# A two-layer decoder on one core: the recurrence over pairs of chunks, and the feed-forward's largest product from 16-bit integers

**Profiler page.** How to read it: one execution, slowest core, us unless ns; L and a number is a source line. 1 busy time by engine, 2 the same in 40 slices (tenths; PEclk the granted TensorE clock), 3 DMA queues, 4 the chain that set the end, 5 groups by cost and what they waited for, 6 DMA issues and landing times. The chain is left out here.

```text
span 5306.6 us, 41568 instructions
## 1 busy us (share of the span) xinstructions
PE 4252.6 (80%) x12881; PEld 2198.2 (41%) x12881; DVE 3682.6 (69%) x3922; ACT 1887.1 (36%) x2715; POOL 2806.0 (53%) x1604
## 2 busy tenths in 40 slices
PE   8997976699999059978827877877877768978886
PEld 6776864344444024433303333333333323434553
DVE  4554448422366856458849999999999976745776
ACT  1111114322344621047734444344443334323332
POOL 4445755000122411028869999999999962222221
PEclk9999997599999579988858999998999989989999
DMA  3422133322366955335462151151151124530000
GB/s 102 118 80 58 64 96 106 128 95 105 130 233 217 381 192 190 143 128 186 160 206 69 55 191 56 55 191 56 55 191 56 55 106 174 205 124 9 32 32 32
DMA packets 367256, 644.90 MB, mean 122 GB/s; under 512 B 67862, under 2 KB 153527, under 8 KB 354498
## 3 DMA queue, kind: packets, MB, share of 16 engines
q1 hardware_dynamic: 329986, 599.31, 32.5%
q10 hardware_dynamic: 37056, 43.00, 2.2%
HBM read 414.05 MB, written 228.16 MB: 121 GB/s over the span
## 5 line engine op out<-in xcount | busy, mean ns | idle before, releaser
L2022 PE MATMUL sc_yp<-sc_Z,sc_idn 128*128 128x512 f32 x2048 | 1045.9, 654 | 423.0 <-ACT sc_yo L1986 169.4
L1946 POOL TENSOR_TENSOR sc_X<-sc_Bm,sc_w 128x1024 f32<-128x1024 f32 x512 | 1190.8, 2359 | 13.3 <-issue 13.3
L2022 PEld LDWEIGHTS sc_yp<-sc_Z,sc_idn 128*128 128x128 f32 x2048 | 412.9, 208 | 1025.5 <-issue 748.5
L1968 ACT ACTIVATE sc_A<-sc_dt,keep_A 128x1024 f32<-128x1024 f32 x512 | 572.0, 1117 | 502.2 <-DVE sc_Z L2058 398.6
L1183 PE MATMUL ff_ps<-ffn_R 128*128 128x512 f32 x1536 | 665.6, 594 | 1.7 <-ACT ff_o L1220 0.9
L1204 PE MATMUL ff_ps<-ffn_downT,ffn_R 128*128 128x512 f32 x768 | 332.2, 595 | 192.7 <-DVE ffn_R L1377 192.5
L2058 DVE TENSOR_TENSOR sc_Z<-sc_A,sc_Cm 128x1024 f32<-128x1024 f32 x352 | 431.1, 1225 | 19.7 <-issue 7.6
L1183 PEld LDWEIGHTS ff_ps<-ffn_R 128*128 128x128 f32 x1536 | 290.7, 190 | 371.1 <-issue 355.6
L2053 DVE TENSOR_TENSOR_SCAN sc_A<-sc_A,sc_hc,sc_X 128x1024 f32<-128x1024 f32 x176 | 412.2, 2342 | 0.0
L2053 DVE TENSOR_TENSOR_SCAN sc_A<-sc_A,sc_X 128x1024 f32<-128x1024 f32 x176 | 401.4, 2281 | 15.6 <-POOL sc_X L1946 15.6
L1952 POOL TENSOR_TENSOR sc_Z<-sc_H,sc_Cm 128x1024 f32<-128x1024 f32 x160 | 376.4, 2352 | 36.4 <-DVE sc_H L2053 36.1
(11 more groups left out here) (344 smaller groups left out, 7459.4 us busy)
## 6 DMA issues: line engine op xcount, KB each, us to landing
sc_Bm<-d_xd SPq DMA_DIRECT2D x64, 512.0 KB, 12.5
sc_Cm<-d_xd SPq DMA_DIRECT2D x64, 512.0 KB, 13.5
ffn_gate_d<-ff_o SPq DMA_DIRECT2D x96, 256.0 KB, 2.3
ff_g<-ffn_gate_d SPq DMA_DIRECT2D x24, 1024.0 KB, 5.9
ffn_up_d<-ff_o SPq DMA_DIRECT2D x96, 256.0 KB, 6.1
ffn_g_d<-ff_z SPq DMA_DIRECT2D x24, 1024.0 KB, 6.2
ffn_R<-ffn_g_d SPq DMA_DIRECT2D x24, 1024.0 KB, 7.1
ffn_R<-ffn_up_d SPq DMA_DIRECT2D x24, 1024.0 KB, 9.5
```

The source lines that it names most:

```text
L1946: nc.gpsimd.tensor_tensor(X[:, k % RX], Bm[:, n], w[:, j % 2], ALU.mult).then_inc(db, 1)
L1968: nc.scalar.activation(A[:, k % 2], dt[:, j % 2], ACT.Exp, scale=keepA[:, n:n + 1]).then_inc(ex, 1)
L2022: last = nc.tensor.matmul(yp[:, e * TB:(e + 1) * TB], idn[:], Z[:, k % RZ, e * TB:(e + 1) * TB], start=(n == 0), stop=(n == NS - 1))
```

**Starting point.**

- Median of three runs: 5309.26 us (5306.51 to 5312.28)
- Profiled execution's own time: 5308.36 us
- Its span: 5306.6 us
- PE busy: 4252.6 us, 80%
- DVE busy: 3682.6 us, 69%
- POOL busy: 2806.0 us, 53%
- ACT busy: 1887.1 us, 36%
- Granted TensorE clock, mean: 0.905
- Recurrence's level matmuls, first to last start: 503.4 to 757.5 us
- Feed-forward projections, first to last start: 1041.2 to 1722.8 us
- Down product, first to last start: 1915.1 to 2247.7 us

**Reference program.**

```python
# first sublayer: recurrence, per channel d
def step(s, xt):
    s = jnp.einsum('bdn,dnm->bdm', s, A) + xt[..., None] * Bp
    y = jnp.einsum('bdn,dn->bd', s, Cp) + Dp * xt
    return (s, y)
...
# third sublayer: feed-forward, hidden size 1536
def act_qdq(x):                       # one scale for the whole tensor
    scale = jnp.maximum(jnp.max(jnp.abs(x)) / 32767, 1e-12)
    return jnp.clip(jnp.round(x / scale), -32768, 32767) * scale
x = act_qdq(x)
up = act_qdq(x @ lpbq_dequant(w_up).T)
gate = act_qdq(x @ lpbq_dequant(w_gate).T)
sig = fixed_qdq_u16(jax.nn.sigmoid(gate))
gate = act_qdq(gate * sig)
o = act_qdq(gate * up)                # needs max |gate * up| first
return o @ lpbq_dequant(w_down).T
```

**Patch.** The recurrence's scan works on pairs of chunks. A first step adds A-power times the even columns to the odd ones, levels 1 to 6 scan the odd columns only, and a last step adds to each even column the odd one before it. Every step has 128 columns or fewer; there are eight in place of seven. The first and the last use the same matrix, kept in a buffer of its own.

In the feed-forward, the pass for the largest product lets ScalarE write |scale · value| as 16-bit integers straight from the loaded tile, so the rounding turns of VectorE and GpSimd go; VectorE multiplies and reduces the integers and writes its products into PSUM. Gate turns take 3 or 4 up tiles each instead of 4, which leaves 8 up tiles after the last turn; the gated values' scale and five of ScalarE's gate turns fall between these. Loads of the first six turns start during the projections, three gated tiles still in SBUF are not loaded again, and the first down block is loaded and partly prepared before the pass ends. That block goes through the last rounding and the product in three pieces.

```diff
 # ssm_stage, TensorE
-                for l in range(LV):
+                for l in range(NS_):                      # NS_ = LV + 1 = 8
...
                         for g in range(GB):
-                            last = nc.tensor.matmul(kv[:, :, sh:], bd[:, u, (i * LV + l) % NL, g], sv[:, :, 0:NJ - sh], start=True, stop=True)
+                            if l == 0:
+                                kv, bm, sv = sums(u)[:, g], b0[:, u, i % 2, g], evens(u)[:, g]
+                            elif l < LV:
+                                sh = 1 << l - 1
+                                kv, bm, sv = sums(u)[:, g, :, sh:], bd[:, u, (i * (LV - 1) + l - 1) % NL, g], odds(u)[:, g, :, 0:NQ - sh]
+                            else:
+                                kv, bm, sv = sums(u)[:, g, :, 1:], b0[:, u, i % 2, g], odds(u)[:, g, :, 0:NQ - 1]
+                            last = nc.tensor.matmul(kv, bm, sv, start=True, stop=True)
 # ssm_stage, GpSimd
             inputs(0)
+            pairs(0)
             for i in range(NP):
-                for l in range(LV):
+                for l in range(1, LV):
...
+                if i + 1 < NP:
+                    pairs(i + 1)
 # ffn_stage, the turns of the gate chain
-                t = NG + PER * i
+                t = tiles(i)          # first(i) = NG + 4 * i - i // 3
 # ffn_stage, loads ahead
+                if i == 3:
+                    early_g2(0, NG)
...
+                if i == 12:
+                    early_up(0, NG)
+                    early_up(2, block_done(0))
...
+            for m in range(6, NT_):
+                sp.wait_ge(cmx, 1 + m - 4 + 1)
+                if not held(m):
+                    load_g2(m)
+                load_up(m)
+                if m == NT_ - 5:
+                    load_block(0)
 # ffn_stage, ScalarE
-                nc.scalar.activation(gc[:, i % NC_], gc[:, i % NC_], ACT.Abs, bias=magic[:]).then_inc(c2, 1)
+                nc.scalar.activation(whole(gate_at(m)), gate_at(m), ACT.Abs, scale=s2.mul).then_inc(c2, 1)
...
+            for q, t in enumerate(rest()):
+                keep_tile(t)
+                if q == 3:
+                    act.wait_ge(s2.ok, 2)
+                if q >= 3:
+                    abs_gate(q - 3)
+            act.wait_ge(us.ok, 2)
+            for m in range(NT_):
+                if m >= AHEAD:
+                    abs_gate(m)
+                abs_up(m)
+                if m == NT_ - 5:
+                    less_magic_block(0)
 # ffn_stage, GpSimd and VectorE
-                nc.gpsimd.tensor_scalar(zc[:, b], zc[:, b], us.mul, MAGIC, ALU.mult, ALU.add).then_inc(c3, 1)
-                nc.vector.tensor_scalar(gc[:, b], gc[:, b], s2.mul, MAGIC, ALU.mult, ALU.add).then_inc(c1, 1)
-                nc.vector.tensor_tensor_reduce(out=zc[:, b], in0=zc[:, b], in1=gc[:, b], scale=1.0, scalar=0.0, op0=ALU.mult, op1=ALU.max,
+                nc.vector.tensor_tensor_reduce(out=po[:, m % 2], in0=whole(up_at(m)), in1=whole(gate_at(m)), scale=1.0, scalar=0.0, op0=ALU.mult, op1=ALU.max,
                                                accum_out=amo[:, m:m + 1]).then_inc(cmx, 1)
...
+            os_.dve_column(nc, dve, amo[:])
+            product(0, 0)
+            os_.dve_part(nc, dve, None, unit[:, 1:2])
             dve.wait_ge(os_.ok, 2)
-            product(0)
-            round_o(0)
+            round_o(0, 0)
+            for p in range(1, NPC):
+                product(0, p)
+                round_o(0, p)
```

More of the change, by code:

```diff
@@ L13 @@
 BF16 = mybir.dt.bfloat16
+I16 = mybir.dt.int16
 B, L, D = 2, 2048, 512
@@ L518, in ssm_stage @@
     NL, NV = 4, 4
+    NS_ = LV + 1
+    NQ = NJ // 2
     with ExitStack() as ctx:
@@ L525, in ssm_stage @@
         bd = s.sb("bd", [P, 2, NL, GB, P])
+        b0 = s.sb("b0", [P, 2, 2, GB, P])
         tb = s.sb("tb", [P, 2, GB, P])
@@ L534, in ssm_stage @@
         loaded = [s.sem(f"loaded{v}") for v in range(NV)]
-        stored, bex, bdx, tbx, obx, rgd, vmm, sev, kmm, kad, ymm, yev = [
+        stored, bex, b0x, bdx, tbx, obx, rgd, vmm, sev, kmm, kad, ymm, yev = [
             [s.sem(f"{n}{u}") for u in range(2)] for n in
-            ("stored", "bex", "bdx", "tbx", "obx", "rgd", "vmm", "sev", "kmm", "kad", "ymm", "yev")]
+            ("stored", "bex", "b0x", "bdx", "tbx", "obx", "rgd", "vmm", "sev", "kmm", "kad", "ymm", "yev")]
         s.start()
@@ L544, in groups, with evens, odds, sums @@
             return slice((2 * i + u) * GB, (2 * i + u + 1) * GB)
+        def evens(u):
+            return S[:, u].rearrange("p g (b j q) -> p g b j q", b=B, q=2)[:, :, :, :, 0]
+        def odds(u):
+            return S[:, u].rearrange("p g (b j q) -> p g b j q", b=B, q=2)[:, :, :, :, 1]
+        def sums(u):
+            return psb[:, u, :, 0:CW // 2].rearrange("p g (b j) -> p g b j", b=B)
         @block.sync
@@ L570, in inputs, with pairs @@
                     expand(nc.gpsimd, be[:, u], keep["bk"][:, groups(i, u)], msk[:]).then_inc(bex[u], 1)
+            def pairs(i):
+                for u in range(2):
+                    pool.wait_ge(kmm[u], 1 + max(i - 1, 0) * NS_)
+                    expand(nc.gpsimd, b0[:, u, i % 2], keep["pw"][:, 0, groups(i, u)], msk[:]).then_inc(b0x[u], 1)
             def level(i, l):
+                k = i * (LV - 1) + l - 1 - NL
                 for u in range(2):
-                    pool.wait_ge(kmm[u], 1 + max(i * LV + l - NL + 1, 0))
-                    expand(nc.gpsimd, bd[:, u, (i * LV + l) % NL], keep["pw"][:, l, groups(i, u)], msk[:]).then_inc(bdx[u], 1)
+                    if k >= 0:
+                        pool.wait_ge(kmm[u], 1 + k // (LV - 1) * NS_ + k % (LV - 1) + 2)
+                    expand(nc.gpsimd, bd[:, u, (k + NL) % NL], keep["pw"][:, l, groups(i, u)], msk[:]).then_inc(bdx[u], 1)
             def kernels(i):
@@ L609, in _ @@
             for i in range(NP):
-                for l in range(LV):
+                for l in range(NS_):
                     for u in range(2):
-                        sh = 1 << l
                         dve.wait_ge(sev[u], 1 + i + 1)
[L614 to L617, removed]
+                        dve.wait_ge(kmm[u], 1 + i * NS_ + l + 1)
+                        dve.wait_ge(kad[u], 1 + i * NS_ + l)
+                        if l == LV:
+                            sv, kv = evens(u)[:, :, :, 1:], sums(u)[:, :, :, 1:]
+                        else:
+                            sh = 1 << l - 1 if l else 0
+                            sv, kv = odds(u)[:, :, :, sh:], sums(u)[:, :, :, sh:]
                         nc.vector.tensor_tensor(sv, sv, kv, ALU.add).then_inc(kad[u], 1)
@@ L649, in _ @@
                     last.then_inc(vmm[u], 1)
-                for l in range(LV):
+                for l in range(NS_):
                     for u in range(2):
-                        sh = 1 << l
-                        pe.wait_ge(bdx[u], 1 + i * LV + l + 1)
                         if l == 0:
+                            pe.wait_ge(b0x[u], 1 + i + 1)
                             pe.wait_ge(sev[u], 1 + i + 1)
-                        pe.wait_ge(kad[u], 1 + i * LV + l)
+                        elif l < LV:
+                            pe.wait_ge(bdx[u], 1 + i * (LV - 1) + l)
+                        pe.wait_ge(kad[u], 1 + i * NS_ + l)
                         for g in range(GB):
-                            sv = S[:, u, g].rearrange("p (b j) -> p b j", b=B)
-                            kv = psb[:, u, g].rearrange("p (b j) -> p b j", b=B)
-                            last = nc.tensor.matmul(kv[:, :, sh:], bd[:, u, (i * LV + l) % NL, g], sv[:, :, 0:NJ - sh], start=True, stop=True)
+                            if l == 0:
+                                kv, bm, sv = sums(u)[:, g], b0[:, u, i % 2, g], evens(u)[:, g]
+                            elif l < LV:
+                                sh = 1 << l - 1
+                                kv, bm, sv = sums(u)[:, g, :, sh:], bd[:, u, (i * (LV - 1) + l - 1) % NL, g], odds(u)[:, g, :, 0:NQ - sh]
+                            else:
+                                kv, bm, sv = sums(u)[:, g, :, 1:], b0[:, u, i % 2, g], odds(u)[:, g, :, 0:NQ - 1]
+                            last = nc.tensor.matmul(kv, bm, sv, start=True, stop=True)
                         last.then_inc(kmm[u], 1)
@@ L665, in _ @@
                     pe.wait_ge(obx[u], 1 + i + 1)
-                    pe.wait_ge(kad[u], 1 + i * LV + LV)
+                    pe.wait_ge(kad[u], 1 + i * NS_ + NS_)
                     for g in range(GB):
@@ L987, in pool_part, with dve_column @@
         nc.gpsimd.partition_all_reduce(self.r[:], self.c[:], P, bass.bass_isa.ReduceOp.max).then_inc(self.red, 1)
+    def dve_column(self, nc, dve, maxima):
+        nc.vector.tensor_reduce(self.c[:], maxima, AX.X, ALU.max).then_inc(self.col, 1)
     def dve_part(self, nc, dve, maxima, unit=None):
-        nc.vector.tensor_reduce(self.c[:], maxima, AX.X, ALU.max).then_inc(self.col, 1)
+        if maxima is not None:
+            self.dve_column(nc, dve, maxima)
```

(212 more changed lines are left out.)

1 line of the change is left out of this document (removed).

**Estimate beforehand.** TensorE was taken to pace the recurrence, with GpSimd close to binding, DMA the largest product, and TensorE the down product. The sum was 5309 − 35 − 57 = 5217 us, range 5195 to 5242.

**After the run.** The edit saved 1.3% of the run time.

The changed kernel takes 5237.74 us (median of four runs, 5234.03 to 5242.26), the kernel before 5308.80 us beside it. The ratio is 0.9866, with a 95% interval of 0.9849 to 0.9883: 71 us less. One run further down, of the recurrence alone, took 6055.04 us at a mean granted clock of 0.703, a slower state of the chip, and is left out of its median.

What follows compares the result with a forecast made beforehand.

Steps and rivals of the forecast that it cites:

- the two stretches that were forecast: Recurrence, 35 us less, and feed-forward from the projections to the down product, 57 us less; they add up.
- Recurrence: Recurrence passes: eight levels at 2 us, 16 us where seven took about 21; 27.5 us a pass, eight passes give 35.
- The fear that reading every second column would run at half rate: Recurrence matmuls, 16 of a level in 3.4 us: about 7 us a pass more, 55 in all; slower, chance 0.03.
- Largest product: Feed-forward, projections to down product: DMA still binds, pass ends at 1849 us, down product at 1858 for 1915, 57 us gained.
- ScalarE's need: Largest-product pass: 24 times 4 us less five early turns, 91 us, so the DMA still binds.
- The DMA's 102 us: Largest-product pass: 39 MB of loads stay, about 102 us at 397 GB/s.
- that the projections stay as they are: Feed-forward projections: the sum 5309 − 35 − 57 gave them no term.
- a remote case: Projections: early loads and ScalarE's extra turns hold up evictions, 40 of the 57 us lost; with half-rate matmuls about 5345; slower 0.03.

**Why the prediction was right in its direction and 21 us too bold.**

The forecast was 92 us less, to 5217 us; measured were 71 us less, 5237.74 us.

The time lies inside the stated range of 5195 to 5242 us, 4 us from its upper end. In part that is luck: the two stretches that were forecast gave 14 us more than the forecast, and a third one, for which it had no term, took 33 back.

**What made the kernel faster.** The main cause is the stretch between the feed-forward's projections (its gate and up tiles on TensorE) and the down product, 63.3 us shorter in the trace, followed by the recurrence with 42.6 us up to the first projection. Against both stand the projections, 33.4 us longer.

**Recurrence: mechanism right, size a little low.** Forecast were eight steps of 2 us for seven that took 21, about 27.5 us a pass, and 35 us in all. Measured were 16 us for the eight steps and passes of 27.3 us, as forecast. What it had too small was the time before: it took the 32 us of a window for a pass, which from start to start was 33.1 us, and 21 us for seven levels that took 22.0. So the stretch from the recurrence's first to its last level matmul became 40.5 us shorter and not 35; with this part of the change alone the kernel took 5269.39 us, 38 less than before (26 to 48). The fear that reading every second column would run at half rate was unfounded: 0.125 us a matmul.

**Largest product: mechanism right, size a little low.** Forecast was that the pass stays bound by the DMA, ends 126 us behind the last projection, and reaches the down product 9 us later: 135 us for 192, 57 us gained. Measured were 122.5 and 6.5 us, together 129.0, with the DMA at 416 GB/s where 397 had been assumed. With the early loads moved behind the gate turns this stretch took 150.4 us, so they are worth about 21 of the 63; how the rest divides among the integers, the tiles not loaded and the block prepared ahead no run shows. The forecast also put ScalarE's need at 91 us; 24 times 4 us less five turns of 2 us are 86, and only the 5.4 us of the first block's subtraction, which the sum does not name, make it 91. The DMA's 102 us lay above either.

**The step that failed: that the projections stay as they are.** The forecast put the two gains into a sum and no term on the projections. It named a threat to them, early loads and extra ScalarE turns that hold up the evictions, but as a remote case, and for the wrong reason. What happened: while TensorE makes the up tiles, VectorE and ScalarE work off 24 turns of a gate chain beside it (load, round, sigmoid, round, multiply, store), and ScalarE also empties the PSUM bank of every tile. The changed turns give TensorE 3.67 up tiles each. Where TensorE ran without a pause, with a third buffer for the gate tiles, 118 matmuls stood in 50 us, eight to a tile, so 3.67 tiles are about 12.4 us and 4 are 13.6. A turn of the gate chain takes 14.1 us with three tiles or with four, because it runs through a load of 6 us into one of only two buffers and then through VectorE, ScalarE and VectorE again. Over 24 turns the chain falls 41 us behind; ScalarE works in order and empties the PSUM banks late, and once the lead of six banks (by the same figures about 20 us of tiles) is used up TensorE waits: 24.0 us in eleven waits, for 0.9 us before. After six of these waits the clock fell too: it averaged 0.97 from 1400 to 1700 us where it had been 1.00 before. The busy time of these matmuls grew by 10.3 us, from 665.6 to 675.9, which with the waits makes the 33.4; 3% of 300 us account for 9 of the 10.

The runs show this directly. With a third buffer for the gate tiles, so that the load leaves the loop, a turn took 12.1 us, the waits vanished, the projections took 678.1 us and the kernel 5197.84 us. With the early loads moved away from the turns and two buffers kept, 22.1 us of waits stayed and the kernel took 5251.57 us, so the loads are not the main cause. With four tiles a turn and two buffers the projections took 683.5 us, but the stretch behind them 152.5 us, and the kernel 5229.20 us.

The Trainium skill (Perfetto Trace Analysis, Optimization Strategy) says that the same gap repeating on an engine that should be saturated can mean too few buffers for the next tile. The trace here agrees: 24.0 us of such gaps with two buffers, none with three.

**It could have been read beforehand.** In the kernel before, VectorE's waits from 1430 to 1720 us (waited for, us in total, times, longest) hold this line:

```profile
DVE ff_g L1293 <- DMA ff_g<-ffn_gate_d: 42.0, 21, 2.4
```

That is once in every turn of the stretch: the chain already waited for its load, 2 us each time. It was running at its own pace of 14.05 us a turn (its multiplies from 1412.48 to 1707.56 us, 21 steps), just above the 13.6 us of four tiles. Over 24 turns that is 11 us, which the lead of six banks hid. A forecast that asks of each turn "what ends last here?" would have seen that shorter turns can't run faster.

**What to carry to other kernels.**

Where one engine's work is interleaved with a chain of another, find the period of both before shifting work between the turns: a chain that passes through a load into one of two buffers has a period of its own, and less work per turn can become waiting, as here. If the chain's first instruction waits for its load turn after turn, try a third buffer before a new order; here it took 40 us off the changed kernel, while the shorter turns with two buffers gained nothing. What it would have given the kernel before no run shows. And count what a change of order touches even in the stage that it is not meant for: gains of 42.6 and 63.3 us came where they were forecast, and 33.4 us were lost in a stage that had no term in the sum.

**What the hardware showed that was not expected.**

A wait of under 2 us can cost TensorE more than the wait. Windows of the changed kernel around the one that ended at 1410.89 us (length, PE busy, granted clock, DMA share, GB/s):

```profile
1405.00:1409.00 4.00, 4.00 (x10) 1.00 1.01 414
1409.00:1411.00 2.00, 0.12 (x2) 1.00 1.01 422
1411.00:1413.00 2.00, 2.00 (x4) 0.79 0.71 279
1413.00:1415.00 2.00, 2.00 (x4) 0.50 0.06 21
1415.00:1419.00 4.00, 4.00 (x10) 0.93 0.71 199
1419.00:1423.00 4.00, 4.00 (x11) 1.00 1.00 399
```

TensorE was idle for 1.88 us; then the granted clock was 0.79 and 0.50 of 2.4 GHz in the next two windows, so it was at the 1.2 GHz level for part of the first and all of the second, and back at 1.00 by 1419 us. The timeline of TensorE alone gives the price:

```profile
1410.89 39.73 PE L1317 MATMUL ff_ps<-ffn_R 128*128 128x512 f32 x88 [1.88 <-ACT ff_o L1361]
...
1495.21 14.00 PE L1317 MATMUL ff_ps<-ffn_R 128*128 128x512 f32 x32 [2.39 <-ACT ff_o L1361]
```

At 118 in 50 us, 88 matmuls would take 37.3 us; behind this wait they took 39.73, 2.4 us more. But not every wait did this. Of the eight of over 1 us, six (1.88 to 4.80 us) were followed by such a fall; behind the one of 2.39 us at 1495.21 us and one of 1.23 us at 1554.50 us the clock stayed at 1.00. So the length of the wait alone doesn't decide, and no run here shows what does. In this kernel the clock averaged 0.97 in each 50 us window from 1400 to 1700 us; with the third buffer, and no waits, it was 1.00 in each from 1400 to 1650 us.

The 16-bit integers did not make VectorE's multiply and reduce faster: it took 2.30 us for 2048 of them, into PSUM, against 2.27 us for 32-bit values in SBUF; what the integers alone or the move to PSUM alone would do no run shows. What they gave is that the rounding turns of VectorE and GpSimd went away.
